# Neighbour sums of a graph layer: gathering every edge tile once into a ring

**Profiler page.** The page is one execution under the profiler, slowest core; times in us unless marked ns, Lnnn a source line. Parts: engine busy times, 40 slices in busy tenths (PEclk is TensorE's granted clock), DMA queues, the critical chain, the costliest instruction groups (busy, mean ns, idle before and its releaser), DMA issues. The chain is left out here.

```text
span 7758.8 us, 194351 instructions
## 1 busy us (share of the span) xinstructions
PE 5989.5 (77%) x46725; PEld 4980.0 (64%) x46725; DVE 5288.3 (68%) x15840; ACT 3704.1 (48%) x19399; POOL 5249.4 (68%) x5032
## 2 busy tenths in 40 slices
PE   1589999999999958999999999994255555555554
PEld 0278888888888836888888888883233333333332
DVE  3878888888888878888888888886533333333334
ACT  0367777777777735777777777773000000000002
POOL 0077777777777705777777777772477777777771
PEclk9999999999999979999999999996555555555556
DMA  5344444444454434444445445443311111111113
GB/s 125 102 140 143 142 144 144 142 144 143 140 145 142 142 109 146 143 142 144 143 143 144 142 141 143 143 141 112 98 53 53 53 53 53 53 53 53 53 53 108
DMA packets 709910, 894.58 MB, mean 115 GB/s; under 512 B 326063, under 2 KB 454999, under 8 KB 709847
## 3 DMA queue, kind: packets, MB, share of 16 engines
q0 software_dynamic: 214032, 548.99, 24.4%
q1 hardware_dynamic: 495815, 344.88, 16.0%
HBM read 824.24 MB, written 68.91 MB: 115 GB/s over the span
## 5 line engine op out<-in xcount | busy, mean ns | idle before, releaser
L927 POOL DMA_INDIRECT a_got<-source_tab,a_index x3328 | 3653.3, 1098 | 1021.5 <-issue 896.9
L964 PE MATMUL a_z_ps<-rel_tabs,a_hot 128*128 128x256 bf16 x16640 | 2370.5, 273 | 59.7 <-DVE a_hot L1068 40.0
L1330 PE MATMUL s_sum_ps<-s_got,s_sel 128*128 128x129 f32 x3328 | 1149.2, 478 | 1116.0 <-DVE s_sel L1346 910.2
L1312 POOL DMA_INDIRECT s_got<-h_tab,s_index x1664 | 1577.7, 948 | 509.4 <-issue 497.6
L1330 PEld LDWEIGHTS s_sum_ps<-s_got,s_sel 128*128 128x128 f32 x3328 | 800.3, 317 | 1464.8 <-DVE acc L1356 706.1
L964 PEld LDWEIGHTS a_z_ps<-rel_tabs,a_hot 128*128 128x128 bf16 x16640 | 1458.6, 98 | 252.0 <-issue 69.0
L1356 DVE TENSOR_TENSOR acc<-acc,s_sum_ps 128x129 f32 x1664 | 482.4, 290 | 1324.5 <-PE s_sum_ps L1330 1174.1
L1068 DVE TENSOR_SCALAR a_hot<-a_row_sb,iota_part 128x512 bf16<-128x512 bf16 x3336 | 1171.5, 352 | 118.6 <-DMA a_row_sb<-row_tab 118.0
L973 PE MATMUL a_z_ps<-a_got,ident 128*128 128x128 f32 x6656 | 1054.0, 291 | 133.5 <-DMA a_got<-source_tab,a_index 124.7
L1014 ACT ACTIVATE a_msg<-a_msg,a_wgt 128x128 f32<-128x128 f32 x3328 | 1064.8, 403 | 155.3 <-DVE a_wgt L1138 155.3
L1100 DVE SCALAR_TENSOR_TENSOR acc<-acc,a_shrink,a_sum_ps 128x129 f32 x3328 | 1109.5, 333 | 9.1 <-DVE acc L1100 2.9
(11 more groups left out here) (194 smaller groups left out, 5215.2 us busy)
## 6 DMA issues: line engine op xcount, KB each, us to landing
a_row_sb<-row_tab SPq DMA_DIRECT2D x834, 256.0 KB
a_got<-source_tab,a_index POOLq DMA_INDIRECT x3328
s_got<-h_tab,s_index POOLq DMA_INDIRECT x1664, 2.5
source_tab<-n_out SPq DMA_DIRECT2D x196, 128.0 KB, 1.7
own_tab<-n_out SPq DMA_DIRECT2D x196, 64.0 KB, 1.5
m_own<-own_tab SPq DMA_DIRECT2D x28, 448.0 KB, 3.7
a_gate<-gate_tab SPq DMA_DIRECT2D x416, 8.0 KB
skip_tab<-l_other SPq DMA_DIRECT2D x1, 6272.0 KB, 23.6
```

Of the source, the lines that this page charges most:

```text
L927: pool.indirect_dma_start(got[:, g, j, :, :].rearrange("p f d -> p (f d)"), None, C.source_tab, bass.IndirectOffsetOnAxis(ap=index[:, par, ...
L964: pe.matmul(z_ps[g % 2][:, j, :], hot[:, g % 2, pack, j, :], C.rel_tabs[:, n, :, :].rearrange("p f d -> p (f d)"), start=(n == 0 and j % 2 ...
L1312: pool.indirect_dma_start(got[:, g, j, 0:D], None, C.h_tab, bass.IndirectOffsetOnAxis(ap=index[:, par, n:n + 1], axis=0)).then_inc(got_in[ ...
L1330: mm = pe.matmul(sum_ps[j // 2][:, j % 2, 0:AW], sel[:, g % 2, j, :], got[:, g, j, :], start=True, stop=True)
```

**Starting point.**

| what | value |
|---|---|
| time, median of 3 runs | 7760.16 us |
| the profiled execution's own time | 7760.55 us |
| its span in the profile | 7758.8 us |
| neighbour sums: first gather to last addition | 5511.85 to about 7598.8 us |
| busy in 500 us of the stage (6100 to 6600): TensorE, VectorE, ScalarE, GpSimd | 276.73, 176.74, 0.00, 378.40 us |
| granted TensorE clock there, as a share of full speed | 0.50 |
| planning stage: VectorE's idle time until its 13 gathers landed | 19.3 us |
| planning stage: VectorE's idle time on stores of columns (13 rounds of five stores) | 36.1 us |

**Reference program.**

```python
h = jnp.maximum(_layernorm(x, axis=-1), 0.0)
# _L1_gnn_ref(h, W, b, src, dst):
neigh_sum = jax.ops.segment_sum(h[src], dst, num_segments=n)
deg = jax.ops.segment_sum(jnp.ones((E,)), dst, num_segments=n)
x = x + relu((h + neigh_sum / jnp.maximum(deg, 1.0)[:, None]) @ W + b)
```

**Change tried.** The planning stage also makes a table of source numbers by edge tile (`tile_tab`, the tiles turned on TensorE, copied by VectorE and stored), and two more rows of `block_tab`: the ring address of each step's tile, and the number of tiles that must have landed. In the neighbour sums the buffer of 16 gathered tiles becomes a ring of 128 slots. GpSimd gathers tile after tile, 98 batches of 16; ScalarE turns the 16 semaphores of the gathers into one count in order (`landed`). TensorE loads from the table, for each group, four ring addresses and the count to wait for, and reads each step's rows at the loaded address. SyncE's batches wait as before on the additions, and those of the tile numbers on `landed`.

```diff
 plan_steps:
+            sp: tile_cols = C.tile_tab.rearrange("(c b) p j -> c p b j", b=P // BATCH)
+            for c in range(CHUNKS):
+                sp.wait_ge(tile_copied, c + 1)
+                sp.dma_start(tile_cols[c], tile_col[:, c % 2, :].rearrange("p (b j) -> p b j", j=BATCH)
+                             ).then_inc(tile_stored[c % 2], 16)
...
+            pe.wait_ge(tiles_cast, 1)
+            for c in range(CHUNKS):
+                if c >= 2:
+                    pe.wait_ge(tile_copied, c - 1)
+                pe.transpose(tile_ps[c % 2][:, :], tile_f[:, c, :], C.ident[:, :]).then_inc(tile_turned, 1)
...
+            dve.tensor_copy(tile_f[:, :, :], edges[:, :, 0, :]).then_inc(tiles_cast, 1)
+            for c in range(CHUNKS):
+                dve.wait_ge(tile_turned, c + 1)
+                if c >= 2:
+                    dve.wait_ge(tile_stored[c % 2], 16 * (c // 2))
+                dve.tensor_copy(tile_col[:, c % 2, :], tile_ps[c % 2][:, :]).then_inc(tile_copied, 1)
             dve.wait_ge(gathered, 16 * CHUNKS)
...
+            dve.tensor_scalar(blk_i[:, 3, :], now[:, 0, :], 1.0, None, ALU.add)
+            done(dve.tensor_copy(ring_i[:, 0, :], now[:, 0, :]))
+            done(dve.tensor_scalar(ring_i[:, 1, :], ring_i[:, 0, :], RING - 1, None, ALU.bitwise_and))
+            dve.tensor_scalar(blk_i[:, 2, :], ring_i[:, 1, :], float(AW), None, ALU.mult)

 neighbour_sums:
+def fetch_values(engine, tab, at, least, most):
+    _, vals = engine.bass.values_load_multi_w_load_instructions(
+        tab[0:1, at:at + GROUP], engines=[engine.engine], min_val=least, max_val=most, ...)
+    return vals
...
-        got = K.sb("got", [P, GPB, GROUP, AW])
+        got = K.sb("got", [P, RING, AW])
...
         @block.gpsimd
-                    wait_alone(pool, pair_summed, k * (BATCH // 2) + (g * GROUP - BATCH + GROUP) // 2, passed)
+                    waits(pool, landed, k * BATCH + (g * GROUP + GROUP - BATCH))
+                    wait_alone(pool, pair_summed, k * (BATCH // 2) + (g * GROUP + GROUP + SPREAD + 1 - RING) // 2, passed)
                     for j in range(GROUP):
                         n = g * GROUP + j
                         pool.indirect_dma_start(
-                            got[:, g, j, 0:D], None, C.h_tab,
-                            bass.IndirectOffsetOnAxis(ap=index[:, par, n:n + 1], axis=0)).then_inc(got_in[n], 16)
-            batches(pool, emit)
+                            got[:, i * BATCH + n, 0:D], None, C.h_tab,
+                            bass.IndirectOffsetOnAxis(ap=index[:, i % 2, n:n + 1], axis=0)).then_inc(got_in[n], 16)
...
+        @block.scalar
+                for n in range(BATCH):
+                    act.wait_ge(got_in[n], k * 16 + 16)
+                    act.sem_inc(landed, 1)
...
         @block.tensor
-                    pe.wait_ge(sel_ready, k * GPB + (g + 1))
+                    wait_alone(pe, sel_ready, k * GPB + (g + 1), passed)
+                    slot = fetch_values(pe, blk[:, par, 1, :], g * GROUP, 0, (RING - 1) * AW)
+                    last = g * GROUP + GROUP - 1
+                    need = pe.value_load(blk[0:1, par, 2, last:last + 1], min_val=1, max_val=EDGE_TILES)
+                    wait_alone(pe, landed, need, passed)
                     for j in range(GROUP):
                         n = g * GROUP + j
-                        pe.wait_ge(got_in[n], k * 16 + 16)
                         if j % 2 == 0:
                             waits(pe, step_added, k * BATCH + (n - 2))
-                        mm = pe.matmul(sum_ps[j // 2][:, j % 2, 0:AW], sel[:, g % 2, j, :], got[:, g, j, :],
-                                       start=True, stop=True)
+                        mm = pe.matmul(sum_ps[j // 2][:, j % 2, 0:AW], sel[:, g % 2, j, :],
+                                       ring[:, bass.ds(slot[j], AW)], start=True, stop=True)
```

More of the change, by code:

```diff
@@ L52 @@
 NEG = -1.0e30
+RING = 128
+TILE_BATCHES = -(-EDGE_TILES // BATCH)
+SPREAD = BLOCKS - 1
 EPS = 1e-5
@@ L191, in plan_steps @@
         ag = K.sb("ag", [NBATCH, 2, BATCH])
-        blk_i = K.sb("blk_i", [NBATCH, 2, BATCH], I32)
+        blk_i = K.sb("blk_i", [NBATCH, 4, BATCH], I32)
+        ring_i = K.sb("ring_i", [NBATCH, 2, BATCH], I32)
+        tile_f = K.sb("tile_f", [P, CHUNKS, P])
+        tile_col = K.sb("tile_col", [P, 2, P], I32)
         zero = K.sb("zero", [4, BATCH])
@@ L197, in plan_steps @@
         first_ps = [K.ps(f"first_ps{i}", [P, P]) for i in range(2)]
+        tile_ps = [K.ps(f"tile_ps{i}", [P, P]) for i in range(2)]
         padded = K.sem("padded")
@@ L220, in plan_steps @@
         last_ready = K.sem("last_ready")
+        tiles_cast = K.sem("tiles_cast")
+        tile_turned = K.sem("tile_turned")
+        tile_copied = K.sem("tile_copied")
+        tile_stored = [K.sem(f"tile_stored{i}") for i in range(2)]
         block = K.block()
@@ L260, in _ @@
                          edges[:, :, :, :].rearrange("p c f e -> p c (f e)")).then_inc(stored, 16)
+            tile_cols = C.tile_tab.rearrange("(c b) p j -> c p b j", b=P // BATCH)
+            for c in range(CHUNKS):
+                sp.wait_ge(tile_copied, c + 1)
+                sp.dma_start(tile_cols[c], tile_col[:, c % 2, :].rearrange("p (b j) -> p b j", j=BATCH)
+                             ).then_inc(tile_stored[c % 2], 16)
             sp.wait_ge(facts_copied, 1)
@@ L299, in _ @@
                 sp.wait_ge(cols_stored[n], 16 * 5 * ((CHUNKS + 1 - n) // 2))
+                sp.wait_ge(tile_stored[n], 16 * ((CHUNKS + 1 - n) // 2))
         @block.tensor
@@ L1257, in _ @@
                 act.activation(a, a, ACT.Relu).then_inc(clipped, 1)
+def fetch_values(engine, tab, at, least, most):
+    _, vals = engine.bass.values_load_multi_w_load_instructions(
+        tab[0:1, at:at + GROUP], engines=[engine.engine], min_val=least, max_val=most,
+        skip_runtime_bounds_check_because="plan_steps makes them from tile numbers below EDGE_TILES")
+    return vals
 def neighbour_sums(nc, C):
@@ L1263, in neighbour_sums @@
         K = Kit(nc, st, "s_")
-        depth = 2
         index = K.sb("index", [P, 2, BATCH], I32)
-        blk = K.sb("blk", [1, 2, BATCH], I32)
+        blk = K.sb("blk", [1, 2, 3, BATCH], I32)
         dstc = K.sb("dstc", [P, 2, BATCH])
-        got = K.sb("got", [P, GPB, GROUP, AW])
+        got = K.sb("got", [P, RING, AW])
         sel = K.sb("sel", [P, 2, GROUP, P])
         sum_ps = [K.ps(f"sum_ps{i}", [P, 2, 2 * P]) for i in range(2)]
+        index_in = [K.sem(f"index_in{i}") for i in range(2)]
         tabs_in = [K.sem(f"tabs_in{i}") for i in range(2)]
@@ L1274, in neighbour_sums @@
         passed = K.sem("passed")
+        landed = K.sem("landed")
         sel_ready = K.sem("sel_ready")
@@ L1279, in neighbour_sums, with batches @@
         acc = C.acc[:, :, :].rearrange("p b w -> p (b w)")
-        def batches(engine, emit):
+        ring = got[:, :, :].rearrange("p r w -> p (r w)")
+        def batches(engine, count, emit):
             for par in range(2):
                 emit(0, par)
-            with engine.Fori(1, NBATCH // 2) as pair:
+            with engine.Fori(1, count // 2) as pair:
                 for par in range(2):
@@ L1289, in _, with step_tables, emit @@
         def _(sp):
+            def step_tables(k0, par):
+                k = k0 + par
+                waits(sp, step_added, k * BATCH - BATCH)
+                sp.dma_start(dstc[:, par, :], C.dst_tab[bass.ds(k, 1), :, :]
+                             .rearrange("b p j -> (b p) j")).then_inc(tabs_in[par], 16)
+                sp.dma_start(blk[0:1, par, :, :], C.block_tab[bass.ds(k, 1), 1:4, :]).then_inc(tabs_in[par], 16)
             def emit(k0, par):
                 k = k0 + par
[L1292 to L1298, removed]
+                waits(sp, landed, k * BATCH - BATCH)
+                sp.dma_start(index[:, par, :], C.tile_tab[bass.ds(k, 1), :, :]
+                             .rearrange("b p j -> (b p) j")).then_inc(index_in[par], 16)
+                step_tables(k0, par)
+            batches(sp, TILE_BATCHES, emit)
+            for k in range(TILE_BATCHES, NBATCH):
+                step_tables(k - k % 2, k % 2)
         @block.gpsimd
         def _(pool):
[L1302 to L1306, removed]
+            pool.memset(got[:, :, D], 1.0).then_inc(cleared, 1)
+            def emit(k, i):
+                pool.wait_ge(index_in[i % 2], (k - i % 2) * 8 + 16)
                 for g in range(GPB):
-                    wait_alone(pool, pair_summed, k * (BATCH // 2) + (g * GROUP - BATCH + GROUP) // 2, passed)
+                    waits(pool, landed, k * BATCH + (g * GROUP + GROUP - BATCH))
+                    wait_alone(pool, pair_summed, k * (BATCH // 2) + (g * GROUP + GROUP + SPREAD + 1 - RING) // 2, passed)
                     for j in range(GROUP):
@@ L1312, in emit, with _ @@
                         pool.indirect_dma_start(
-                            got[:, g, j, 0:D], None, C.h_tab,
```

(39 more changed lines are left out.)

**Outcome.** Change in run time: +1.5%.

The changed kernel takes 7874.05 us, the median of 4 runs (7869.7 to 7880.2), against 7758.59 us (7755.51 to 7762.1, 4 runs) before: 1.0149 of it, with a 95% interval of 1.0132 to 1.0167. It is about 115 us slower.

A forecast was written before the change was run, and what follows sets the result against it. Gathers on GpSimd were taken to bound the neighbour sums, with consumers bounding them late in the stage: 7760 - 120 (gathers saved) + 15 (late stretches) + 15 (planning) = 7670 us, 8 times in 10 between 7635 and 7745.

The forecast's parts named there:

- In the neighbour sums GpSimd sets the pace: Neighbour sums before the change: 1664 gathers, one per step, at 1.254 us each bound the stage, about 2087 us.
- chain of mask, products and additions: Neighbour sums, each group of four steps: 3.65 us without gather waits; the change adds two register loads on TensorE.
- 0.85 us, plus 0.1 us: Neighbour sums, TensorE: two loads with semaphore and register steps, plus the turn of a batch, make a group 4.6 us.
- the prediction's row for a load of four: Neighbour sums, TensorE's queue: a load of four addresses was taken to last 0.330 us.
- The prediction's way to the slower side: Neighbour sums: TensorE's loads and waits cost 1.45 us, a group 5.2 us, kernel near 7850 us; slower had chance 0.13.
- The 15 us that it set aside for stretches late in the stage: Neighbour sums, late, where blocks change often: consumers bound the stage instead of gathers, some 15 us lost.
- The saved gathers are worth 120 us: Neighbour sums, GpSimd: 1568 gathers, 96 fewer at 1.254 us each, save 120 us if gathers still set the pace.
- The planning stage costs 15 us: Planning stage: 13 turned tiles and table stores, mostly fitting into a 19.3 us wait for gathers, charged 15 us.
- The ring and the counting on ScalarE lie off the path: Neighbour sums: the ring of gathered tiles and ScalarE's counting were claimed to lie off the path; no time charged.

**Why the prediction was wrong.**

The main cause of the 115 us is that two register loads, a bounds check and their waits were put between the mask and the first product of each group of four steps, in a chain that no other work overlaps. With the same instructions moved ahead of the wait for the mask the kernel took 7768.34 us, 0.9997 of the time before. With the load of four addresses done twice it took 8054.36 us, 1.0365 of the time before where the changed kernel took 1.0149: 168 us more.

- *"In the neighbour sums GpSimd sets the pace", at 1.254 us a gather.* Right for the kernel before. There it also hid the consumers' chain: a load of one value with its check in that chain, without any ring, moved the time by nothing (7770.63 us beside 7771.61).
- *The change puts the loads into the chain of mask, products and additions, and that chain becomes the question.* Right, and it named the cause. It took the chain without the loads from the stage's first groups, 3.65 us. The changed kernel's first groups, with the loads, took 4.91 us; in its loop they took 5.18, and the first groups do not show that difference of 0.27 us.
- *The loads with the semaphore and register steps around them cost "0.85 us, plus 0.1 us" for the turn of a batch: 4.6 us a group.* This is the step that failed: the mechanism was right and the term of the loads too small. From the end of the mask to the first product the changed kernel takes 1.57 us in the loop and the kernel before 0.13 (medians over the groups), so the loads, the check and the waits cost 1.44 us and not 0.85. A group measured 5.18 us with all tiles landed, and 2184.9 / 416 = 5.25 us over the whole stage. The two loads last 0.33 and 0.31 us, as the prediction's row for a load of four said; the check of the loaded value (0.151 + 0.018 us), the semaphore steps (0.051 us each) and the gaps between instructions of the queue, some 0.5 us of the 1.44, were too little in it. Moving the loads and the landed wait ahead of the mask's wait took a group from 5.18 to 4.00 us, so 1.18 of the 1.44 us can be hidden. One more load of four, in the chain, costs 0.40 to 0.42 us a group, against 0.33 of its duration. At 4.6 us the group would have lain under the 5.0 us of its gathers; at 5.25 it lies above. The error in the term is 416 x 0.65 = 270 us; some 68 of them lie in the room that the forecast had left under the gathers (2087 - 120 + 15 = 1982 us for the stage, against 416 x 4.6 = 1914), and the rest is the miss of 204 us. The prediction's way to the slower side, loads of 1.45 us, 5.2 us a group and 7850 us, is what happened, and its sizes were right. The 15 us that it set aside for stretches late in the stage, where the consumers would set the pace, hung on the same 4.6 us.
- *The saved gathers are worth 120 us if gathers still set the pace.* Not tested by the change itself, because they did not. But even with the loads out of the chain the time was only that of before. One cause is a coupling that the prediction did not see: one engine loads both the tile numbers and the steps' tables and waits for the landed count before both, so steps cannot run ahead of tile numbers and some 78 us of steps stay over behind the last gather (7532.6 to 7610.4 us). With the loads moved and the tile numbers loaded by another engine the kernel took 7739.18 us, 0.9956 of before (0.994 to 0.9973). The coupling alone taken away, with the loads left between mask and product, gave 7882.19 us, 1.0143 of before, so it had no part in the 115 us. Of the other 80 or so the trace gives an account, not a run: the gathers take 1.305 us each there in place of 1.253, 82 us in all. 120 - 82, less the 8 to 13 us for the new tables, leaves 25 to 30 us, and 31 were measured.
- *The planning stage costs 15 us.* The first gather behind it, of the attention part, starts 13.4 us later (407.3 us in place of 393.9); the term was about right. The neighbour sums begin only 7.9 us later, as the attention part between, which the change leaves alone, took some 6 us less in this execution.
- *The ring and the counting on ScalarE lie off the path.* Right, though the profile puts 1247.6 us of TensorE's idle time down to that count. Groups took 5.18 us also after the last gather had landed, and with ring and count in place, but the loads moved, the 115 us were gone.

**What to carry to other kernels.**

A register load from a table, its check and the wait on what it holds belong ahead of the wait for the slow partner, where the queue does them while others work: here 1.18 us a group cost nothing ahead of it and set the pace behind it. When the work of the pacing engine is cut, ask first how long the next chain is, row by row on its queue, with gaps and checks, and then whether anything still ties the two together, such as one engine that loads the tables of both. An edit that adds an unused load may leave the program as it was; count the instructions in the trace before reading the time.

**What the runs showed of the hardware that was not expected.**

A gather issued by GpSimd lasts longer if it starts while VectorE's mask instruction runs, and only then. Counted between 5600 and 7400 us in the kernel with the loads moved ahead of the mask's wait and the tile numbers loaded by another engine: 322 of 1380 gathers start within a mask and last 1.187 us on average, the other 1058 last 0.94 us and none of them over 1.0. The longer one is, the more of the mask was left: with 0.59 us left the gather took 1.41 us, with 0.38 us left 1.19, which in both cases ends it about 0.82 us behind the mask's end. The other order holds neither: 207 masks that start while a gather runs take 0.69 us like the rest, and those gathers 0.94. The additions, which read one of their inputs from PSUM, do not do this: 242 gathers start within an addition and outside a mask, and none takes over 0.96 us. In the kernel before only 45 of 1437 gathers start within a mask (1.084 us on average), because a group kept step with four gathers and its mask fell at the same place between their starts; in the changed kernel it was 260 of 1385. Spread over all gathers the longer ones make 322 x 0.243 / 1380 = 0.057 us each, against 0.004 in the kernel before, which is the whole 0.052 us by which a gather became dearer. So the steady step of the old pipeline had kept the two apart, which no plan says and only the trace shows. No run took the mask away, so this rests on the trace alone.

The Trainium skill, page "SBUF — State Buffer", section "Who interferes with whom", says that a VectorE instruction with two SBUF inputs contends with a GpSimd instruction that reads SBUF, and that issue order decides who blocks. The trace agrees with the first: the mask has two inputs in SBUF, the gather reads its index there, and of the gathers that did not start within a mask 0 of 1058 were held. Of the second it shows one side alone: a gather that starts after the mask is held, but a mask that starts after the gather is not (0.69 us, 207 times). The same section counts `tensor_tensor` among the instructions that did not stall a DMA, from another probe; these indirect DMAs were held for up to half a microsecond (1.46 against 0.94 us), and here the measurement decides.
